# Two small PSUM copies of a fused Mamba and mixture-of-experts kernel move from VectorE to ScalarE

## What was changed

The two copies leave VectorE's `pre(c)` and enter ScalarE's `pre(c)` as activations with the function Copy. For chunks 1 to 15 the slots are the same, 5 and 52. For chunk 0, cT goes behind slot STEPS - 1 (that is -1, since `at` is -64) and no longer behind slot 2. The waits on semaphores are those of before, and so are the semaphores that are raised. Nothing else moves on TensorE, GpSimd or SyncE.

```
--- VectorE, pre(c)
-                def logits():
-                    w.wait_ge(s_rtmm, c + 1)
-                    w.wait_ge(s_gl, 2 * (c - 1))
-                    dve.tensor_copy(glog[p][:, :, :],
-                                    (pre_ps if c else moe_ps)[:, 0:J * 2 * E].rearrange("p (j e) -> p j e", j=J)).then_inc(s_glog, 1)
-                if c:
-                    yield at + 5
-                    logits()
...
-                yield at + (52 if c else STEPS + 2)
-                w.wait_ge(s_btr, c + 1)
...
-                dve.tensor_copy(cT[p][:, :, :], pre_ps[:, 0:J * XW].rearrange("p (j e) -> p j e", j=J)[:, :, DTR + DS:]
-                                ).then_inc(s_cT, 1)
-                if c == 0:
-                    yield 5
-                    logits()
--- ScalarE, pre(c), behind the two xnT copies
+                def logits():
+                    w.wait_ge(s_rtmm, c + 1)
+                    w.wait_ge(s_gl, 2 * (c - 1))
+                    act.activation(glog[p][:, :, :],
+                                    (pre_ps if c else moe_ps)[:, 0:J * 2 * E].rearrange("p (j e) -> p j e", j=J), ACT.Copy).then_inc(s_glog, 1)
+                if c:
+                    yield at + 5
+                    logits()
--- ScalarE, pre(c), behind the four y copies
+                yield at + (52 if c else STEPS - 1)
+                w.wait_ge(s_btr, c + 1)
...
+                act.activation(cT[p][:, :, :], pre_ps[:, 0:J * XW].rearrange("p (j e) -> p j e", j=J)[:, :, DTR + DS:], ACT.Copy
+                                ).then_inc(s_cT, 1)
+                if c == 0:
+                    yield 5
+                    logits()
```

More of the change, by code:

```diff
@@ L753, in pre @@
                         dve.tensor_tensor(xs[p][:, g, :], xs[p][:, g, :], dt[p][:, g, :], ALU.mult).then_inc(s_u, 1)
-                yield at + (52 if c else STEPS + 2)
-                w.wait_ge(s_btr, c + 1)
-                if c >= 2:
-                    w.wait_ge(s_sum, J * NON * (c - 1))
-                    w.wait_ge(s_term, J * len(OFF) * (c - 1))
-                dve.tensor_copy(cT[p][:, :, :], pre_ps[:, 0:J * XW].rearrange("p (j e) -> p j e", j=J)[:, :, DTR + DS:]
-                                ).then_inc(s_cT, 1)
-                if c == 0:
-                    yield 5
-                    logits()
             def stats(n, slots):
@@ L987, in pre @@
                     act.activation(y[p][:, j, :], skip_bank(c, j)[:, :], ACT.Copy).then_inc(s_yin, 1)
+                yield at + (52 if c else STEPS - 1)
+                w.wait_ge(s_btr, c + 1)
+                if c >= 2:
+                    w.wait_ge(s_sum, J * NON * (c - 1))
+                    w.wait_ge(s_term, J * len(OFF) * (c - 1))
+                act.activation(cT[p][:, :, :], pre_ps[:, 0:J * XW].rearrange("p (j e) -> p j e", j=J)[:, :, DTR + DS:], ACT.Copy
[3 more added lines that the diff above has]
+                    logits()
             def normalize(n, at):
```

## The program it belongs to

```
xn = layernorm(x)
# branch 1: Mamba block (512 channels, state of 16), layer norm, two-layer FFN, layer norm
xs, z = split(xn @ in_proj.T);  xs = silu(causal_conv4(xs) + conv_b)
dt_r, Bm, Cm = split(xs @ x_proj.T)              # 16 + 16 + 16 columns
dt = softplus(dt_r @ dt_proj.T + dt_proj_b)
h[t] = exp(dt[t] * A) * h[t-1] + dt[t] * Bm[t] * xs[t]
y[t] = sum_n h[t, :, n] * Cm[t, n]  + D * xs[t];  y = y * silu(z);  y @ out_proj.T
# branch 2: 8 experts, the top 2 weighted
logits = cosine(xn, centroids) + xn @ w_route.T;  gates = softmax(top2(logits))
out2 = sum_e gates[e] * (gelu(xn @ w1[e] + b1[e]) @ w2[e] + b2[e])
out = x + branch1 + out2
```

## The kernel as it stood

| | |
|---|---|
| median of 3 runs | 2186.29 us (2186.09 to 2187.61) |
| profiled execution | 2184.03 us, of which 2182.2 us are the span from first to last instruction |
| busy | VectorE 2093.1 us (96%), TensorE 1937.0 us (89%), GpSimd 1847.9 us (85%), ScalarE 1545.9 us (71%) |
| mean granted TensorE clock | 0.948 of full speed |
| chain that ended last | VectorE 45%, TensorE 25%, issue 15%, ScalarE 7%, GpSimd 6% |

### Its profile

How to read it: one execution, slowest core, us unless ns; L and a number is a source line. 1 busy time by engine, 2 the same in 40 slices (tenths; PEclk the granted TensorE clock), 3 DMA queues, 4 the chain that set the end, 5 groups by cost and what they waited for, 6 DMA issues and landing times.

```text
span 2182.2 us, 29382 instructions
## 1 busy us (share of the span) xinstructions
PE 1937.0 (89%) x9542; PEld 1344.2 (62%) x9542; DVE 2093.1 (96%) x2703; ACT 1545.9 (71%) x2413; POOL 1847.9 (85%) x1516
## 2 busy tenths in 40 slices
PE   7779898998989899898998989899898998989787
PEld 5346575765657566575665657566575765657566
DVE  4899999999999999999999999999999999999994
ACT  5666877768677676777768677776877768676643
POOL 4687988988989798997989989898988989989882
PEclk8889999999989999899999999999998999989999
DMA  4211212222121221212222121221211222121210
GB/s 157 63 59 44 82 57 61 72 70 84 58 74 54 82 73 64 80 60 61 69 73 83 57 74 55 82 75 63 80 60 61 69 73 84 56 76 45 78 58 20
DMA packets 103896, 149.86 MB, mean 69 GB/s; under 512 B 10936, under 2 KB 53568, under 8 KB 103616
## 3 DMA queue, kind: packets, MB, share of 16 engines
q1 hardware_dynamic: 103744, 147.99, 21.6%
HBM read 138.78 MB, written 9.18 MB: 68 GB/s over the span
## 4 chain that ended last, share of the span: by engine, by line
DVE 45%; PE 25%; issue 15%; ACT 7%; POOL 6%; DVEq 0%; DMA 0%; POOLq 0%; ACTq 0%; SPq 0%
DVE hrows L669 25%; DVE y L681 15%; PE hT L390 5%; PE moe_ps L645 5%; PE side_ps L502 4%; POOL bu L1111 4%; PE moe_ps L624 3%; DVE pre_ps L745 2%; PE side_ps L521 2%; PE pre_ps L453 2%; ACT dA_ps L878 1%; ACT hid L1097 1%; PE pre_ps L442 1%; DVE xres L863 1%; ACT xs L954 1%
## 5 line engine op out<-in xcount | busy, mean ns | idle before, releaser
L1111 POOL TENSOR_TENSOR bu<-xs,bbc 128x1024 f32<-128x1024 f32 x512 | 1220.5, 2391 | 40.2 <-DVE hrows L669 34.9
L878 ACT ACTIVATE dA_ps<-dt,alog_s 128x512 f32<-128x512 f32 x992 | 673.3, 686 | 458.8 <-DVE hrows L669 455.0
L390 PE MATMUL hT<-ident,hrows 128*128 128x128 f32 x4096 | 623.9, 286 | 164.4 <-DVE y L681 159.8
L390 PEld LDWEIGHTS hT<-ident,hrows 128*128 128x128 f32 x4096 | 496.6, 147 | 432.0 <-DVE y L681 183.5
L681 DVE SCALAR_TENSOR_TENSOR y<-hT,cT,y 128x512 f32<-128x512 f32 x960 | 698.4, 728 | 26.8 <-PE hT L390 25.2
L669 DVE TENSOR_TENSOR_SCAN hrows<-dA_ps,carry,bu 128x512 f32<-128x512 f32 x496 | 629.3, 1273 | 1.7 <-POOL bu L1111 1.6
L669 DVE TENSOR_TENSOR_SCAN hrows<-dA_ps,bu 128x512 f32<-128x512 f32 x496 | 599.2, 1213 | 3.4 <-ACT dA_ps L878 3.0
L624 PE MATMUL moe_ps<-xnT,m1w 128*128 128x512 f32 x512 | 250.2, 611 | 6.8 <-ACT hid L1083 4.2
L645 PE MATMUL moe_ps<-m2w,hid 128*128 128x256 f32 x1024 | 239.4, 379 | 0.0
L645 PEld LDWEIGHTS moe_ps<-m2w,hid 128*128 128x128 f32 x1024 | 190.8, 190 | 23.9
L1294 POOL TENSOR_TENSOR hid<-hid,grow 128x512 f32<-128x512 f32 x128 | 169.5, 1330 | 0.2 <-DMA grow<-g_rows 0.2
(11 more groups left out here) (211 smaller groups left out, 2449.4 us busy)
## 6 DMA issues: line engine op xcount, KB each, us to landing
bbc<-b_rows SPq DMA_DIRECT2D x256, 256.0 KB, 3.2
grow<-g_rows SPq DMA_DIRECT2D x128, 256.0 KB, 3.4
m1w<-in_m SPq DMA_DIRECT2D x128, 128.0 KB, 2.0
xn<-in_x SPq DMA_DIRECT2D x16, 512.0 KB, 5.0
xres<-in_x SPq DMA_DIRECT2D x16, 512.0 KB, 5.4
out_y<-hres SPq DMA_DIRECT2D x15, 512.0 KB, 3.2
win_s<-in_win SPq DMA_DIRECT2D x1, 1024.0 KB
f_s<-in_f SPq DMA_DIRECT2D x2, 512.0 KB, 5.0
```

Source lines behind the costliest of these rows:

```text
L390: t = pe.transpose(hT[i % NHT][:, g * P:(g + 1) * P], hrows[:, (q * G + g) % NH, j * P:(j + 1) * P], ident[:, :])
L878: act.activation(dA_tile(s), dt[c % 2][:, g, :], ACT.Exp, scale=nega[:, g, n:n + 1]).then_inc(s_dA, 1)
L1111: pool.tensor_tensor(bu[i % NBU][:, :, :], xs[c % 2][:, 2 * half:2 * half + 2, :], bbc[q % NBB][:, :].unsqueeze(1).to_broadcast([P, 2, T]) ...
```

## On the chip

The edit hardly moved the run time (-0.19%).

The median went from 2186.29 us to 2181.61 us (17 runs each). The ratio of the runs is 0.9981 with a 95% interval of 0.9974 to 0.9989: 4.2 us less by the ratio, 2.4 to 5.7 by the interval; the two medians themselves differ by 4.7 us. Either is more than twice the forecast of 1.8 us. The interval leaves out "no change", but the 4.2 us (0.19%) do not pass the 0.2% that the prediction asked of a "faster".

What follows compares the result with a forecast made beforehand. VectorE was taken as the pacer (96% busy), except where full TensorE makes it wait. Glog gave 14 x 0.13 = 1.8 us, cT and start 0, so 2186.3 - 1.8 = 2184.5 us; range 2181.8 to 2188.5 us.

Steps and rivals of the forecast that it cites:

- faster: Whole-kernel outcome: a median below 2181.9 us, about 0.2% or 4.4 us less; chance 0.09.
- A glog copy costs VectorE 0.13 us, 14 of them 1.8 us: Slot 5, chunks 2 to 15: without the logits copy the scan comes 0.13 us earlier, 1.8 us gained in sum.
- The Trainium skill's figure: VectorE reads from PSUM: 120 cycles plus one per element, 0.19 us for 64 elements; as price, 2.7 us instead of 1.8.
- The cT copies give nothing: Slot 52, chunks 1 to 15: the wait for TensorE's transpose swallows each 0.13 us; priced 0, other end 2.0 us.
- the foretold row: VectorE's multiply-add at slot 60, waiting for TensorE's transpose: wait to grow from 0.18 to about 0.31 us.
- The start gives nothing at its two places: Chunk 0 and chunk 1's first glog: later transpose waits take back any gain; 0, ends -0.4 and +0.7 us.
- ScalarE has room, and L442's lateness is covered: ScalarE idles 1.21 us at slot 5, 3.18 at slot 52; glog lands 0.15 us later, costing TensorE's projection L442 nothing.
- The profiled execution comes to 2182.2 us: Whole kernel: the profiled execution of 2184.0 us less the 1.8 us of the glog copies.
- The median of the runs lies 2.26 us above the profiled execution: Whole kernel: distance carried over to the changed kernel, giving a forecast median of 2184.5 us.
- the full gain: Rival: glog, cT and start all count, 1.8 + 2.0 + 0.4 = 4.2 us, giving 2182.1 us; chance 0.17.
- Its remark on half-speed stretches that fall better: Part of the full-gain rival: if TensorE's half-speed stretches at slot 32 also fall better, the gain passes 4.4 us.

Runs made afterwards that it cites:

- early fill: Changed kernel plus one VectorE reduction of 1720 constant elements at slot 5 ahead of chunk 2; 2185.68 us, 0.9997 against before.
- late fill: Changed kernel plus the same VectorE reduction of constant elements at slot 5, but ahead of chunk 15; 2184.69 us, 0.9994 against before.
- slot 6 kernel: Changed kernel with the logits copy of chunks 2 to 15 one slot later on ScalarE; 2215.67 us, 1.0133 against before.
- before, second: The kernel before, unchanged, profiled once more; this execution took 2186.51 us.
- after, second: The changed kernel, with nothing further changed, profiled once more; this execution took 2181.75 us.
- the cut: Kernel before, with three convolution multiply-adds of chunk 2, group 0 covering 1 column instead of 512; 2183.68 us, 0.9989.

## Review

### Why the prediction was right or wrong

- *A glog copy costs VectorE 0.13 us, 14 of them 1.8 us.* Right: 14 steps, 1.82 to 1.87 us in three profiles.
- *The Trainium skill's figure* ("VectorE: DVE Perf Modes", the TRN2 errata) led to 0.19 us a copy, 2.7 us for 14. As a duration this is near the 0.21 us of the trace; as a price it is not, for that is 0.13 us.
- *The cT copies give nothing.* Right, shown by the kernel that moves them alone (1.0001) and by the distance of 16.59 us in three profiles. The wait grew less at the foretold row (0.18 to 0.22, not 0.31) because part of it came up some slots earlier.
- *The start gives nothing at its two places.* The wait turned into one for the transpose as foretold, and the decay of slot 3 came late as foretold. Whether the start is worth something in the median is not settled: the start column of the two profiles of before differs by 1.59 us with no change of code. Up to 177 us the changed kernel and both fills are the same code, and there their profiles show +0.58 and +0.42 (changed kernel), -0.02 (early fill) and +1.59 (late fill).
- *ScalarE has room, and L442's lateness is covered.* Right; the slot 6 kernel shows how little more would be.
- *The profiled execution comes to 2182.2 us.* It took 2181.84, but this closeness is partly luck: beside the 1.87 us of slot 5 it holds +0.58 us at the start and -0.84 us at slots 24 to 47, which nearly cancel and which no term of the sum names.
- *"The median of the runs lies 2.26 us above the profiled execution, so the forecast for a median is 2186.3 - 1.8".* This is the step that failed. I took the distance of 2.26 us as a constant. The first profile was a rare kind of execution, with full clock from 2010 to 2040 us, while the second, near the median, has 0.94 there and loses 1.5 us in the last chunk. The change removed 1.9 us of work, and both its profiles have full clock there. That 13 of its 17 runs (below 2182.6 us) and only two of the 33 runs of before (below 2185.0 us) are of that kind is inferred from their times, for only two executions of each kernel have a trace, and the mean granted clock of a whole run does not tell them apart (0.948 in the four longest runs of the changed kernel and in most of the others). Between the two profiles that are near their medians (before, second, and after, second) the 4.8 us are 1.8 at slot 5, 1.5 in the last chunk, 1.2 at the start and 0.4 at slots 24 to 47. Of these only the 1.8 us are shown to be the change's own.
- *The rival "the full gain" gave 2182.1 us, close to the measurement, but for a reason that is shown wrong:* its 2.0 us for cT do not exist. Its remark on half-speed stretches that fall better fits, at another place than the slot 32 that I named.

What stays open is why most runs of the changed kernel escape the stretch. The time of arrival alone does not decide: the profile of the cut started the last chunk at 2009.13 us and lost 1.99 us there, a profile of the changed kernel started it at 2009.15 and lost none, and the first profile of before started it at 2011.47 and lost none either. Two fills of 1.9 us brought the medians back by 4.1 and 3.1 us, which suggests that the time of arrival matters on average; one cut of 1.7 us gave 2.4 us and none of the fastest times, which speaks against it as the whole cause. The difference from 1.9 us is not shown to belong to this change more than to any other change of 2 us.

### What to carry to other kernels

Price an instruction by the distance between the starts around it, and then look for the next wait behind it: if the engine that is waited for was released ahead of the instruction, the gain ends there. A distance between two fixed instructions on either side (16.59 us here) shows this better than the wait's own size. And when one profile lies some us off the median, look at a second one before subtracting small terms from it.

### What the runs showed of the hardware

- A VectorE addition of 64 columns with both inputs in SBUF lasted up to 1.7 us beside GpSimd's 2.4 us products and ended 0.08 us after them, thirteen times; the one with no product beside it took 0.215 us. Filler work of this form is not small.
- A memset of 64 columns on VectorE lasted 112 ns and cost 0.01 to 0.02 us in this place; a PSUM copy of the same size lasted 210 ns and cost 0.13 us.
- Two executions of one program differed by 1.5 us in the last chunk, with the granted clock of the same window at 1.00 and 0.94. The profiles of its relatives fall the same way: nothing lost at 1.00, 1.3 to 2.6 us lost at 0.94.
